# Two 16-bit identity products over the whole array ahead of three matmul families in each step of a delta-rule scan

## Chip, cores and metric

One core of a Trainium2 chip. The metric is the device time of one launch in microseconds, the median of several runs; lower is better.

## The reference, cut to what matters

The network is two layers: gated delta-rule attention, a top-1 mixture of experts, a linear causal attention and a top-2 mixture of experts, each followed by a layer norm of its output added to its input. The input is 2 sequences of 2048 tokens with 128 features. The change touches the first attention alone, and of it the part that runs along the sequence. For each of 4 heads, with chunks of 64 tokens, keys and queries of 16 features and values of 32:

```python
def step(S, xs):
    qc, kc, vc, bc = xs
    kb = kc * bc[:, None]
    A = jnp.tril(kb @ kc.T, -1)
    U = solve_triangular(eye + A, vc * bc[:, None] - kb @ S, lower=True)
    o = qc @ S + jnp.tril(qc @ kc.T) @ U
    return (S + kc.T @ U, o)
```

## The kernel before

Everything is 32-bit float and stays in on-chip memory where it can. The stages run one after the other: projections (`stage_project`), inverses of the small triangles (`stage_invert`), the scan (`stage_delta`), the close of that layer, then the experts, the second attention and its experts. The change is in `stage_delta`.

The scan is re-blocked: a block is 128 tokens of one sequence, cut into `NC` = 4 chunks of `CH` = 32 tokens that lie one under another on the 128 partitions. There are `PER` = 16 blocks in a sequence, and the 2 sequences and 4 heads give `N8` = 8 independent pairs. One step `t` handles block `t` of both sequences for all heads. Its work on TensorE is five families of 32 products (8 pairs by 4 chunks) and four short ones. In a family the product of chunk c reads partitions 32c and up and writes partitions 32c and up (the fourth family 64(c // 2) and up), so that it uses one 32-row strip of the array; consecutive products are on different strips. A 32-bit product stands in the trace as two records, so that a family has 64.

- `first` (L606, through `apply`): the triangle's first inverse `tb[0]` on values and keys, into `psY`. `across` (L626): the other half's coupling, into `psZ`. `second` (L606 again): the inverse `tb[1]` on that, into `psW`. The three solve the triangular system of a step, one step ahead of its use; together they are the solve's three families.
- `against_w` (L645): the solved keys against keys and queries, into `psF`. `with_u` (L656): the solved values against them, into `psK`, two banks used in turn by even and odd steps.
- `scan(t, c)` (L667), four times in a step, one for each chunk c: the state `S`, which the chunk before has left, times the transfer matrices `mq`. It has 8 products (16 records), all in one strip with 16 rows.

ScalarE copies `psY`, `psZ` and the outputs (L711, L715, L719), VectorE forms the remainders `uw` from `psW` (L749), the transfers `mq` from `psF` (L753, L755) and copies the next state from `psK` to `S` (L744) after every `scan`. GpSimd spreads the inverses into `tb` (L596). SyncE's queue fetches `vk_now`, `gk_now`, `kq_now` for the coming step. Semaphores tie all of this together, and TensorE's order is written out by hand in `step`:

```python
first(t + 1); scan(t - 1, 0, 1 - i); against_w(t, i, loads)
scan(t - 1, 1, 1 - i); across(t + 1); scan(t - 1, 2, 1 - i)
with_u(t, i); scan(t - 1, 3, 1 - i); second(t + 1)
```

A hardware loop of `PER // 2 - 1` = 7 rounds calls `step` twice, so there are 14 steps in it. Ahead of the loop a part of the families is issued without scans, and behind it the last block's scans follow one another.

`psY`, `psZ`, `psW`, `psF` each take 384 of the 512 32-bit columns of one bank of the accumulation memory; with the two `psK` of two banks each all eight banks are taken. `ident` is a 128 by 128 identity in 32-bit floats, made by GpSimd in the first stage.

Of the kernel before, what the change touches and what calls it, by code (L numbers as in the profile page):

```python
# [6 lines left out]
F32 = mybir.dt.float32  # L7
U32 = mybir.dt.uint32
I32 = mybir.dt.int32
ALU = mybir.AluOpType  # L10
ACT = mybir.ActivationFunctionType
AX = mybir.AxisListType

P = 128
# [12 lines left out]
RW = DV + DK  # L27
# [76 lines left out]
def stage_project(nc, io, sb):  # L104

    with ExitStack() as st:
# [41 lines left out]
        with nc.Block() as block:  # L148
# [198 lines left out]
            def _(dve):  # L347
# [12 lines left out]
                def normalise(g):  # L360
# [5 lines left out]
                    dve.wait_ge(n_step, g + 1)  # L366
                    nc.vector.tensor_scalar(rn[:, :].bitcast(I32), n2[:, :].bitcast(I32), -0.5, MAGIC, ALU.mult, ALU.add).then_inc(guess, 1)

# [153 lines left out]
def stage_delta(nc, io, sb):  # L522

    N8 = B * H
    with ExitStack() as st:
# [6 lines left out]
        def bank(name, shp):  # L532
            return st.enter_context(nc.psum_tensor(name, shp, F32))
# [6 lines left out]
        y0, zz, uw = (tmp(n, [P, N8 * RW + CH]) for n in ("y0", "zz", "uw"))  # L540
        mq = [tmp(f"mq{i}", [P, N8, RW]) for i in range(2)]
        S = tmp("S", [P, N8 * DV])
        psY, psZ, psW, psF = bank("d_psY", [P, N8, RW]), bank("d_psZ", [P, N8, RW]), bank("d_psW", [P, N8, RW]), bank("d_psF", [P, N8, RW])
        psK = [bank(f"d_psK{i}", [P, 2, 512]) for i in range(2)]

        vk_in, gk_in, y_ps, y_sb, z_ps, z_sb, w_ps, uw_done, f_ps, c_ps, mq_done, s_ps, s_sb, o_done, const, passed = (
# [21 lines left out]
        with nc.Block() as block:  # L568
            @block.sync
            def _(sp):  # L570
                for t in range(PER):
                    if t:
                        sp.wait_ge(y_ps, t)
                    sp.dma_start(vk_now[:, :, :].rearrange("p h c -> p (h c)"), vk[:, t].rearrange("p b h c -> p (b h c)")).then_inc(vk_in, 16)
                    if t:
                        sp.wait_ge(z_ps, t)
                    sp.dma_start(gk_now[:, :, :].rearrange("p h c -> p (h c)"), gk[:, t].rearrange("p b h c -> p (b h c)")).then_inc(gk_in, 16)
                    if t >= 2:
                        sp.wait_ge(c_ps, t - 1)
                    sp.dma_start(kq_now[t % 2][:, :, :].rearrange("p h c -> p (h c)"), kq[:, t].rearrange("p b h c -> p (b h c)")).then_inc(kq_in[t % 2], 16)  # L580
                sp.wait_ge(vk_in, 16 * PER)
                sp.wait_ge(gk_in, 16 * PER)
                for i in range(2):
                    sp.wait_ge(kq_in[i], 16 * PER // 2)
# [14 lines left out]

            @block.tensor  # L600
            def _(pe):
                def apply(i, right, out, done):

                    for bh in range(N8):
                        for c in range(NC):
                            mm = nc.tensor.matmul(out[row(c), bh], tb[i][:, bh // H, bh % H].rearrange("p s i -> p (s i)")[row(c)],  # L606
                                                  right(bh)[row(c)], start=True, stop=True)
                    mm.then_inc(done, 1)

                def first(t, start=False):  # L610
                    pe.wait_ge(vk_in, 16 * t + 16)
                    if not start:
                        pe.wait_ge(y_sb, t)
                    pe.wait_ge(expanded[0], t + 1)
                    pe.sem_inc(passed, 1)
                    apply(0, lambda bh: vk_now[:, bh], psY, y_ps)

                def across(t, start=False):
                    pe.wait_ge(gk_in, 16 * t + 16)
                    pe.wait_ge(y_sb, t + 1)  # L620
                    if not start:
                        pe.wait_ge(z_sb, t)
                    pe.sem_inc(passed, 1)
                    for bh in range(N8):
                        for c in range(NC):
                            mm = nc.tensor.matmul(psZ[row(c), bh], gk_now[key(c), bh], y0[key(c), bh * RW:(bh + 1) * RW], start=True, stop=True)  # L626
                    mm.then_inc(z_ps, 1)

                def second(t, start=False):
                    pe.wait_ge(expanded[1], t + 1)  # L630
                    pe.wait_ge(z_sb, t + 1)
                    if not start:
                        pe.wait_ge(uw_done, t)
                    pe.sem_inc(passed, 1)
                    apply(1, lambda bh: zz[:, bh * RW:(bh + 1) * RW], psW, w_ps)

                def against_w(t, i, loads, start=False):
                    pe.wait_ge(kq_in[i], loads)
                    if not start:
                        pe.wait_ge(mq_done, t)  # L640
                    pe.wait_ge(uw_done, t + 1)
                    pe.sem_inc(passed, 1)
                    for bh in range(N8):
                        for c in range(NC):
                            mm = nc.tensor.matmul(psF[row(c), bh], uw[row(c), bh * RW + DV:bh * RW + DV + CH],  # L645
                                                  kq_now[i][row(c), bh], start=True, stop=True)
                    mm.then_inc(f_ps, 1)

                def with_u(t, i, start=False):

                    if not start:
                        pe.wait_ge(o_done, t)
                        pe.sem_inc(passed, 1)
                    for bh in range(N8):
                        for c in range(NC):
                            mm = nc.tensor.matmul(psK[i][side(c), c % 2, bh * DV:(bh + 1) * DV], kq_now[i][row(c), bh],  # L656
                                                  uw[row(c), bh * RW:bh * RW + DV], start=(bh == 0), stop=False, skip_group_check=True)
                    mm.then_inc(c_ps, 1)

                def scan(t, c, i):  # L660

                    pe.wait_ge(s_sb, NC * t + c + 1)
                    if c == 0:
                        pe.wait_ge(mq_done, t + 1)
                    pe.sem_inc(passed, 1)
                    for bh in range(N8):
                        mm = nc.tensor.matmul(psK[i][side(c), c % 2, bh * DV:(bh + 1) * DV], mq[i][key(c), bh],  # L667
                                              S[key(c), bh * DV:(bh + 1) * DV], start=False, stop=True, skip_group_check=True)
                    mm.then_inc(s_ps, 1)

                def step(t, i, loads):
                    first(t + 1)
                    scan(t - 1, 0, 1 - i)
                    against_w(t, i, loads)
                    scan(t - 1, 1, 1 - i)
                    across(t + 1)
                    scan(t - 1, 2, 1 - i)
                    with_u(t, i)
                    scan(t - 1, 3, 1 - i)
                    second(t + 1)  # L680

                pe.wait_ge(const, 1)
                first(0, True)
                across(0, True)
                second(0, True)
                first(1)
                pe.wait_ge(const, 2)
                against_w(0, 0, 16, True)
                across(1)
                with_u(0, 0, True)  # L690
                second(1)
                with pe.Fori(0, PER // 2 - 1) as m:
                    step(2 * m + 1, 1, 16 * m + 16)
                    step(2 * m + 2, 0, 16 * m + 32)
                t = PER - 1
                scan(t - 1, 0, 0)
                against_w(t, 1, 16 * PER // 2)
                scan(t - 1, 1, 0)
                with_u(t, 1)
                scan(t - 1, 2, 0)  # L700
                scan(t - 1, 3, 0)
                for c in range(NC):
                    scan(t, c, 1)
# [280 lines left out]

XW = D + 2
F16 = mybir.dt.float16
BF16 = mybir.dt.bfloat16
PAIRS = E * (E - 1) // 2
HALF = P // 2
GR = (B * L + PAIRS * (HALF - 1)) // P + 1  # L990
# [19 lines left out]
def stage_single(nc, io, sb, tag, w_in, wa, wb, b2):  # L1010
# [8 lines left out]
    with ExitStack() as st:  # L1019
# [22 lines left out]
        read_at = tmp("read_at", [P, TILES], U32)  # L1042
        tile_no, past, e_of, e_half = tmp("tile_no", [P, 1]), tmp("past", [P, E]), tmp("e_of", [P, 1]), tmp("e_half", [P, 1], BF16)
        pack, words = tmp("pack", [P, WORDS], BF16), tmp("words", [1, WORDS], I32)
        b1_rows = tmp("b1_rows", [E * NF, P])
# [36 lines left out]
        with nc.Block() as block:  # L1082
# [152 lines left out]
            def _(dve):  # L1235
# [63 lines left out]
                def roots(m):  # L1299
                    s = slice(batches[m][0], batches[m][-1] + 1)  # L1300
                    link(v.tensor_scalar(ve[:, s], mv[:, s, 1], EPS, None, ALU.add))
                    link(v.tensor_scalar(rs[:, s].bitcast(I32), ve[:, s].bitcast(I32), -0.5, MAGIC, ALU.mult, ALU.add))
                    newton_dve(v, rs[:, s], nt[:, s], ve[:, s], root, 9 * m)
# [378 lines left out]
def stage_pairs(nc, io, sb, tag, v_in, wac, wb):  # L1682
# [7 lines left out]
    with ExitStack() as st:  # L1690
# [32 lines left out]
        both = tmp("both", [P, 1], BF16)  # L1723
        pack, words = tmp("pack", [P, WORDS], BF16), tmp("words", [1, WORDS], I32)
        row = [tmp(f"row{i}", [P, XW]) for i in range(ROWS)]
# [447 lines left out]
```

## Time and profile before

| | us |
|---|---|
| median of 3 runs | 961.77 |
| lowest, highest | 954.65, 969.89 |
| the profiled execution | 966.13 |
| its span, first to last instruction | 964.4 |
| its mean granted TensorE clock (share of full speed) | 0.747 |
| TensorE matmuls busy in the span | 717.7 (74%) |

The profiled execution is one run of the program, with every instruction recorded. Its rows show the engines apart: PE is TensorE's products and PEld its weight loads. The granted clock is 1.0 at 2.4 GHz and 0.5 at 1.2 GHz; a value between is a mean over a stretch that had both. In a timeline row that merges several instructions, the time is from the start of the first to the end of the last, and the matmuls overlap one another, so the distance between two rows' starts tells more than the length of one. The loop of the scan lies between about 158 and 332 us of the span.

### The profile page before, as it was taken

The page shows a single profiled execution, that of the slowest core. Times are in us where ns is not written, and L with a number is a line of the kernel's source. Part 1 is how long each engine was busy: PE and PEld are TensorE (multiplying, and loading weights), DVE is VectorE, ACT ScalarE, POOL GpSimd, SP SyncE. Part 2 cuts the span into 40 slices and gives each one's busy share as a digit, 9 for nine tenths or more (in the row PEclk, how much of TensorE's full clock was granted, in tenths as well). Part 3 has the DMA queues.
Part 4 walks back from the last instruction along what each step waited for, and adds up shares of the span by engine and source line. Part 5 has one row for each costly group of instructions (what it writes and reads, how often), then busy time and mean ns, then how long its engine had stood idle before and what let it go on. Part 6 is the DMA issues. An engine that isn't in the chain of part 4 may idle for free. (4 is left out here: it accounts for less than half of the span.)

```text
span 964.4 us, 33751 instructions
## 1 busy us (share of the span) xinstructions
PE 717.7 (74%) x13664; PEld 551.4 (57%) x13664; DVE 458.0 (47%) x1364; ACT 349.0 (36%) x823; POOL 309.2 (32%) x503
## 2 busy tenths in 40 slices
PE   5677008999999967639786288899932999989881
PEld 4566007999999956528775045676731444444441
DVE  4574521222222267455556034457548475665753
ACT  5444011222222145416453125345220555455541
POOL 3576211111111021143776634200011344444432
PEclk9876555555555556559999579799765899999996
DMA  3000231111111064074453100000005323332420
GB/s 95 8 13 20 73 114 56 46 44 38 49 44 38 15 188 139 12 156 136 151 164 107 44 24 23 16 4 4 4 1 91 105 84 92 97 93 85 94 77 0
DMA packets 62385, 63.76 MB, mean 66 GB/s; under 512 B 12431, under 2 KB 51902, under 8 KB 62016
## 3 DMA queue, kind: packets, MB, share of 16 engines
q1 hardware_dynamic: 57056, 52.35, 17.8%
q0 software_dynamic: 5216, 9.87, 4.9%
q8 instruction: 75, 1.23, 0.5%
q14 instruction: 38, 0.31, 0.1%
HBM read 20.50 MB, written 11.93 MB: 34 GB/s over the span
## 5 line engine op out<-in xcount | busy, mean ns | idle before, releaser
L667 PE MATMUL d_psK<-S,mq 16*48 16x32 f32 x1024 | 92.0, 259 | 3.0 <-DVE S L744 3.0
L1878 PE MATMUL e_psH<-wac,e_xT 128*64 x184 | 90.0, 612 | 5.3 <-DVE e_up_w L2086 3.6
L1880 PE MATMUL e_psH<-e_up_w,e_xT 128*64 128x512 f32 x184 | 90.1, 613 | 0.0
L667 PEld LDWEIGHTS d_psK<-S,mq 16*48 16x48 f32 x1024 | 84.5, 183 | 8.5 <-issue 3.6
L744 DVE COPY S<-d_psK 16x256 f32<-16x256 f32 x64 | 27.1, 423 | 128.7 <-PE d_psK L667 128.7
L596 POOL TENSOR_TENSOR tb<-tinv,mb 128x128 f32<-128x128 f32 x64 | 24.3, 401 | 154.4 <-PE d_psW L606 141.2
L1823 POOL DMA_INDIRECT e_row<-xe_dram,e_read_at x46 | 44.6, 969 | 88.9 <-DVE spare L2069 66.0
L1828 POOL DMA_INDIRECT out<-spare,e_write_at x46 | 46.6, 1013 | 48.7 <-ACT spare L1955 37.2
L1899 PE MATMUL e_psY<-vb,e_hT 128*64 x368 | 50.2, 279 | 15.4 <-issue 14.1
L719 ACT ACTIVATE spare<-d_psK 32x256 f32<-32x256 f32 x64 | 23.9, 374 | 99.1 <-PE d_psK L667 99.1
L1223 ACT ACTIVATE e_hT<-e_psH,e_b 128x128 f32<-128x128 f32 x156 | 44.6, 368 | 38.0 <-PE e_psH L1179 32.2
L1899 PEld LDWEIGHTS e_psY<-vb,e_hT 128*64 128x64 f32 x368 | 39.0, 137 | 24.6 <-issue 24.6
L1179 PE MATMUL e_psH<-e_xT,e_up_w 128*128 128x128 f32 x312 | 44.4, 287 | 10.5 <-issue 7.9
L1135 POOL DMA_INDIRECT e_row<-xe_dram,e_read_at x39 | 38.7, 993 | 39.5 <-DVE spare L1294 25.1
L1902 PE MATMUL e_psY<-e_down_w,e_hT 128*64 128x128 f32 x368 | 50.3, 280 | 0.0
L606 PE MATMUL d_psY<-vk_now,tb 32*32 32x48 f32 x1024 | 24.5, 276 | 31.1 <-DMA vk_now<-vk 28.9
L1179 PEld LDWEIGHTS e_psH<-e_xT,e_up_w 128*128 128x128 f32 x312 | 39.5, 198 | 13.8 <-issue 10.9
L1609 DVE TENSOR_TENSOR spare<-l_psA,l_tri 128x512 f32<-128x512 f32 x64 | 39.7, 680 | 15.2 <-PE l_psA L1437 15.2
L2062 DVE TENSOR_TENSOR e_h<-e_pre,e_psH 128x512 f32<-128x512 f32 x46 | 31.6, 687 | 31.6 <-issue 18.7
L1878 PEld LDWEIGHTS e_psH<-wac,e_xT 128*64 128x64 f32 x184 | 21.7, 137 | 39.0 <-issue 36.1
L1187 PE MATMUL e_psY<-wb,e_hT 128*128 x312 | 41.9, 277 | 2.8 <-DVE e_y L1292 1.5
L1889 PEld LDWEIGHTS e_psT<-ident,e_h 128*128 128x128 f32 x184 | 19.3, 140 | 39.0 <-issue 27.6
(348 smaller groups left out, 1715.6 us busy)
## 6 DMA issues: line engine op xcount, KB each, us to landing
e_down_w<-vb SPq DMA_DIRECT2D x92, 128.0 KB
e_up_w<-wa SPq DMA_DIRECT2D x39, 256.0 KB
xe_dram<-xe SPq DMA_DIRECT2D x2, 2080.0 KB, 13.5
vk_now<-vk SPq DMA_DIRECT2D x16, 192.0 KB, 2.1
kq_now<-kq SPq DMA_DIRECT2D x16, 192.0 KB, 2.1
outs_dram<-spare SPq DMA_DIRECT2D x39, 64.0 KB
r<-in_L_attn_hidden_states SPq DMA_DIRECT2D x8, 256.0 KB, 4.9
gk_now<-gk SPq DMA_DIRECT2D x16, 128.0 KB, 2.0
```

Of the source, the lines that this page charges most:

```text
L667: mm = nc.tensor.matmul(psK[i][side(c), c % 2, bh * DV:(bh + 1) * DV], mq[i][key(c), bh], S[key(c), bh * DV:(bh + 1) * DV], start=False, s ...
L1135: pool.indirect_dma_start(out=row[g % ROWS][:, :], out_offset=None, in_=x_dram, in_offset=bass.IndirectOffsetOnAxis(ap=read_at[:, g:g + 1] ...
L1179: mm = nc.tensor.matmul(psH[g % 3][:, f], up_w[g % WDEEP][:, f * P:(f + 1) * P], xT[g % 2][:, :], start=True, stop=True)
L1187: mm = nc.tensor.matmul(psY[g % 2][:, 0:D], hT[g % DEEP][:, f], wb[:, bass.ds(who * NF + f, 1)].rearrange("p a d -> p (a d)"), start=(f == ...
L1223: act.activation(hT[g % DEEP][:, f], psH[g % 3][:, f], ACT.Gelu, bias=b1[:, bass.ds(who * NF + f, 1)]).then_inc(h_done, 1)
L1609: v.tensor_tensor(A[pair][:, r].rearrange("p k j l -> p (k j) l"), psA[r][:, :, :].rearrange("p k (j l) -> p (k j) l", l=C), tri[:, :].uns ...
L1823: pool.indirect_dma_start(out=row[g % ROWS][:, :], out_offset=None, in_=x_dram, in_offset=bass.IndirectOffsetOnAxis(ap=read_at[:, g:g + 1] ...
L1828: pool.indirect_dma_start(out=out, out_offset=bass.IndirectOffsetOnAxis(ap=write_at[:, g:g + 1], axis=0), in_=z[:, g], in_offset=None, bou ...
L1878: nc.tensor.matmul(psH[g % 2][0:HALF, j], xT[g % 2][:, 0:HALF], wac[:, bass.ds(who[0][j], 1)].rearrange("p a f -> p (a f)"), start=True, s ...
L1880: mm = nc.tensor.matmul(psH[g % 2][HALF:P, j], xT[g % 2][:, HALF:P], up_w[g % 2][j][:, :], start=True, stop=True)
L1899: nc.tensor.matmul(psY[0:HALF, j], hT[g % 2][:, j, k * P:k * P + HALF], wb[:, bass.ds(who[0][j] * NF + k, 1)].rearrange("p a d -> p (a d)" ...
L1902: mm = nc.tensor.matmul(psY[HALF:P, j], hT[g % 2][:, j, k * P + HALF:(k + 1) * P], down_w[g % DEEP][:, j, k], start=(k == 0), stop=(k == N ...
```

## The change

`psY`, `psZ`, `psW` become views of the first 384 columns of banks that are now declared whole, and the 128 columns behind them are named `rest[0]` to `rest[2]`. Each of the 14 steps issues two products ahead of `first`, two ahead of `across` and two ahead of `second`: stationary and moving operand are both the first 128 16-bit words of every row of `ident` (its bits read as bfloat16), 128 rows by 128 columns, and the output goes to `rest`. Nothing reads it, no semaphore is raised by them and they wait for none. The same tile is both operands. In all 84 products are added, none outside the loop.

```diff
@@ stage_delta
-        psY, psZ, psW, psF = bank("d_psY", [P, N8, RW]), bank("d_psZ", [P, N8, RW]), bank("d_psW", [P, N8, RW]), bank("d_psF", [P, N8, RW])
+        solved_in, crossed_in, second_in = (bank(f"d_ps{n}", [P, 512]) for n in "YZW")
+        psY, psZ, psW = (t[:, 0:N8 * RW].rearrange("p (h c) -> p h c", c=RW) for t in (solved_in, crossed_in, second_in))
+        rest = [t[:, N8 * RW:N8 * RW + P] for t in (solved_in, crossed_in, second_in)]
+        psF = bank("d_psF", [P, N8, RW])
...
             def _(pe):
+                half_words = sb["ident"][:, :].bitcast(BF16)[:, 0:P]
+
+                def full_array(bank):
+
+                    for _ in range(2):
+                        nc.tensor.matmul(bank[:, :], half_words, half_words, start=True, stop=True)
+
...
                 def step(t, i, loads):
+                    full_array(rest[0])
                     first(t + 1)
                     scan(t - 1, 0, 1 - i)
                     against_w(t, i, loads)
                     scan(t - 1, 1, 1 - i)
+                    full_array(rest[1])
                     across(t + 1)
                     scan(t - 1, 2, 1 - i)
                     with_u(t, i)
                     scan(t - 1, 3, 1 - i)
+                    full_array(rest[2])
                     second(t + 1)
```

TensorE's instructions from the end of the code ahead of the loop through one step, in the kernel before. The names are those above; `x32` counts products, and ISA and REGISTER_ALU are semaphore and register work of the engine's sequencer.

```order
L606 MATMUL d_psW<-zz,tb 32x48 x32
L692 UNCONDITIONAL_BRANCH
...
L606 MATMUL d_psY<-vk_now,tb 32x48 x32
...
L667 MATMUL d_psK<-S,mq 48x32 x8
...
L645 MATMUL d_psF<-kq_now,uw 32x48 x32
...
L667 MATMUL d_psK<-S,mq 48x32 x8
L626 MATMUL d_psZ<-y,gk_now 32x48 x32
...
L667 MATMUL d_psK<-S,mq 48x32 x8
L656 MATMUL d_psK<-uw,kq_now 48x32 x32
...
L667 MATMUL d_psK<-S,mq 48x32 x8
L606 MATMUL d_psW<-zz,tb 32x48 x32
...
L606 MATMUL d_psY<-vk_now,tb 32x48 x32
```

The same place in the changed kernel, where all lines from there on have moved by 10 or 11 numbers (L606 is L617, L667 is L678, L656 is L667).

```order
L706 UNCONDITIONAL_BRANCH
L611 MATMUL d_psY<-ident 128x128 x2
...
L617 MATMUL d_psY<-vk_now,tb 32x48 x32
...
L678 MATMUL d_psK<-S,mq 48x32 x8
...
L656 MATMUL d_psF<-kq_now,uw 32x48 x32
...
L678 MATMUL d_psK<-S,mq 48x32 x8
L611 MATMUL d_psZ<-ident 128x128 x2
L637 MATMUL d_psZ<-y,gk_now 32x48 x32
...
L667 MATMUL d_psK<-uw,kq_now 48x32 x32
...
L678 MATMUL d_psK<-S,mq 48x32 x8
L611 MATMUL d_psW<-ident 128x128 x2
L617 MATMUL d_psW<-zz,tb 32x48 x32
```

Nothing changes its place; the pairs on `ident` stand ahead of `psY`, `psZ` and `psW`. The other engines' instructions are as before.

## Rows read from the trace of the kernel before

**Rows 1.** Page, part 2: TensorE's granted clock in 40 slices
```profile
PE   5677008999999967639786288899932999989881
PEclk9876555555555556559999579799765899999996
```

**Rows 2.** Windows: stretch, then busy us (count) of PE, PEld, DVE, ACT, POOL; PEclk, DMA share, GB/s
```profile
200.00:250.00 50.00, 49.56 (x1592) 47.09 (x1594) 11.80 (x29) 10.60 (x25) 6.08 (x16) 0.52 0.12 42
...
450.00:500.00 50.00, 40.92 (x340) 38.24 (x339) 30.87 (x116) 26.96 (x103) 34.22 (x38) 1.00 0.47 143
...
650.00:700.00 50.00, 47.62 (x1469) 35.21 (x1471) 30.18 (x82) 19.46 (x38) 2.36 (x2) 0.88 0.02 4
```

**Rows 3.** Waits of the scan, 145 to 345 us: total us, times, longest
```profile
DVE S L744 <- PE d_psK L667: 128.7, 64, 3.5
...
PE d_psK L667 <- DVE S L744: 3.0, 5, 0.6
```

**Rows 4.** Timeline of one step: start us, length, engine, line, operation, tiles, shapes, count
```profile
219.04 1.50 PE L606 MATMUL d_psW<-zz,tb 32*32 32x48 f32 x64
...
220.35 1.50 PE L606 MATMUL d_psY<-vk_now,tb 32*32 32x48 f32 x64
...
221.78 1.48 PE L667 MATMUL d_psK<-S,mq 16*48 16x32 f32 x16
...
223.20 1.50 PE L645 MATMUL d_psF<-kq_now,uw 32*32 32x48 f32 x64
...
231.32 1.50 PE L606 MATMUL d_psW<-zz,tb 32*32 32x48 f32 x64
```

**Rows 5.** Timeline of the step with a stretch at the high clock
```profile
243.99 1.50 PE L606 MATMUL d_psW<-zz,tb 32*32 32x48 f32 x64
...
245.30 1.51 PE L606 MATMUL d_psY<-vk_now,tb 32*32 32x48 f32 x64
...
246.74 1.24 PE L667 MATMUL d_psK<-S,mq 16*48 16x32 f32 x16
...
247.91 0.88 PE L645 MATMUL d_psF<-kq_now,uw 32*32 32x48 f32 x64
...
248.72 0.90 PE L667 MATMUL d_psK<-S,mq 16*48 16x32 f32 x16
...
249.55 0.88 PE L626 MATMUL d_psZ<-y,gk_now 16*32 16x48 f32 x64
...
253.76 1.50 PE L606 MATMUL d_psW<-zz,tb 32*32 32x48 f32 x64
```

**Rows 6.** Windows of 2 us around it, and around the second one
```profile
244.00:246.00 2.00, 2.00 (x102) 2.00 (x104) 0.86 (x2) 0.38 (x1) 0.39 (x2) 0.50 0.27 98
...
248.00:250.00 2.00, 2.00 (x121) 1.89 (x125) 0.76 (x2) 0.72 (x2) 0.00 (x0) 1.00 0.26 94
320.00:322.00 2.00, 2.00 (x117) 1.89 (x120) 0.72 (x2) 0.67 (x2) 0.00 (x0) 1.00 0.00 0
```

**Rows 7.** Timelines of whole-array products in other stages; L1160's ns min/median/max
```profile
81.19 1.91 PE L248 MATMUL psG<-wall,hT 128*128 128x128 f32 x8
82.89 1.00 PE L258 MATMUL psE<-ident,kqn 128*128 128x128 f32 x4
...
415.91 0.45 PE L1160 MATMUL e_psR<-e_at_col,e_at_pos 128*128 128x39 f16 x8 [6.92 <-DVE e_at_col L1277]
...
L1160 PE MATMUL e_psR<-e_at_col,e_at_pos x32: 201/202/215, 415.9 to 422.3; 128*128 128x39 f16 x32
...
691.44 1.11 PE L1487 MATMUL l_psR<-ident,xe 128*128 128x128 f32 x4
692.48 0.65 PE L1459 MATMUL l_psO<-l_qT,l_S 32*32 32x64 f32 x16
...
697.68 2.08 PE L1479 MATMUL l_psR<-l_wT,l_oT 128*128 128x128 f32 x8
699.68 0.54 PE L1459 MATMUL l_psO<-l_qT,l_S 32*32 32x64 f32 x12
```

More of the change, by code:

```diff
@@ L9 @@
 I32 = mybir.dt.int32
+BF16 = mybir.dt.bfloat16
 ALU = mybir.AluOpType
@@ L986 @@
 F16 = mybir.dt.float16
-BF16 = mybir.dt.bfloat16
 PAIRS = E * (E - 1) // 2
```

## The prediction, made before the changed kernel ran

> **What bounds the kernel now.** I read the page's slices first, then windows of 50 us, then the waits inside the scan, then its timeline. The slices show TensorE nearly always busy between the seventh and the fourteenth of the forty, and a granted clock of 5 tenths in the same slices [rows 1]. The windows say it sharper: from 200 to 250 us TensorE has a product in flight for 49.56 of 50 us at a granted clock of 0.52, while from 450 to 500 us, where every product spans 128 rows, 40.92 busy us go with 1.00, and from 650 to 700 us, with strips of 32 and 64 rows, 47.62 go with 0.88 [rows 2]. So being busy is not what the clock follows here; how much of the array the busy time fills seems to be. No other engine is near its limit in the scan: VectorE works 11.80 of those 50 us [rows 2], and the longest wait is VectorE's for TensorE, 128.7 us, against 3.0 us the other way round [rows 3]. TensorE's order is the bound, and its clock sets the length of each piece. Only that length counts; a faster copy would be worth nothing.
>
> **A step and its pieces.** A step from `second` to `second` takes 231.32 - 219.04 = 12.28 us [rows 4], and one with the loop's branch in it 243.99 - 231.32 = 12.67 us [rows 4, 5]; the mean is 12.47. `second` lasts 220.35 - 219.04 = 1.31 us to the start of `first`, without any hand-off between them, `first` 221.78 - 220.35 = 1.43 and a `scan` 223.20 - 221.78 = 1.42 us [rows 4]. The 16 records of a scan cost as much as the 64 of a family, because all 16 are in one strip.
>
> **What the clock is worth.** There are two stretches at 2.4 GHz in this stage, around 249 and around 321 us [rows 6]. In the first one `against_w` lasts 248.72 - 247.91 = 0.81 us and the scan behind it 249.55 - 248.72 = 0.83 us [rows 5], against 1.43 and 1.42 at 1.2 GHz. The step that holds it takes 253.76 - 243.99 = 9.77 us [rows 5] where its neighbour of the same kind takes 12.28, so a stretch is worth 2.5 us. What TensorE did before the clock rose was `second`, `first` and the start of a scan, in direct succession [rows 5]; the same succession stands in every step, and in twelve of fourteen the clock stayed low. It is therefore near the edge there. What it did before the clock fell again was `against_w`, two scans and `across` [rows 5], which is thin work: two of the four pieces have 16 rows in use in one strip, and `across` has 16 of 32 rows in each.
>
> **What the change adds.** Six products a step, 84 in all, on an engine that never idles; nothing is removed and nothing else moves. Each needs all four strips, and each operand is in place since the first stage, so there is no new wait and no new queue behind one. Their output lies behind the columns that ScalarE and VectorE read, in banks whose last reader is done before the family that follows would be let through anyway.
>
> The streaming part. The nearest rows of a 16-bit product over the whole array are the eight of L1160, with 39 columns, at a low clock: 0.45 us for eight, of which the last one's own length is 0.20 (its median, nearly all of it latency that the others hide), so 0.25 / 7 = 0.036 us each [rows 7]. That is one column for each cycle of 1.2 GHz (39 / 1.2 = 0.033), loads included. For 128 columns it is 0.107 us, 0.21 us a pair, 0.64 us a step.
>
> The switching part. A product over the whole array can't start while a strip is still streaming, and the strips can't while it is. Eight 32-bit products of 128 columns in a row start 82.89 - 81.19 = 1.70 us apart at 1.2 GHz, 0.213 each [rows 7]. Eight such between two groups of strips take 699.68 - 697.68 = 2.00 us, so 0.30 more, and four take 692.48 - 691.44 = 1.04 us, 0.19 more than 0.85 [rows 7]. Ahead of `across` and `second` a hand-off between a scan and a family is paid already, so I take the smaller one there, 0.21 + 0.19 = 0.40 us a pair. At the seam from `second` to `first` none is paid now, and 0.30 would be the nearer row; but part of that excess is a 32-bit load of 128 columns, which a 16-bit load doesn't have. I take 0.40 there as well. That gives 1.20 us a step and 14 x 1.20 = 16.8 us. The low end is streaming alone, 14 x 0.64 = 9.0 us. The high end takes 0.30 at all three and another 0.12 at the seam (1.43 - 1.31, the hand-off that it hasn't got today): 3 x 0.51 + 0.12 = 1.65 us a step, 23.1 us. Below nothing this part can't go, as TensorE has no idle time for it to fall into.
>
> **What it may give back.** The pairs put 128 rows in use for 0.64 us of a step of 13.7 us, under 5% of its time. They stand on both sides of `second` and ahead of `first`, just where the clock has risen twice, which makes a rise likelier; they also lengthen that succession and the whole step by a tenth, which thins the rest. Once risen, the clock meets `against_w`, scans and `across` as before, with one pair in them, 0.11 us long at the high clock. I see nothing there that would hold it up, so each rise should again be worth some 2.5 us and no more. With a number of rises between none and six against the two of before, this term runs from +5 to -10 us; I take two, hence 0.
>
> The sum is made against the profiled execution, 966.13 us (span 964.4, and 1.7 around it): 966.1 + 16.8 = 983, so a step of 13.7 us on the mean. That run lies 4.4 us over the median of the runs shown; on the median's scale the forecast is 961.8 + 16.8 = 978.6 us.
>
> **Two rules of the Trainium skill.** The trace has 49.56 busy us of 50 at a granted clock of 0.52 [rows 2]. The Trainium skill, TensorE: Matmul & The Clock Gate, section "Why this matters for your kernels", asks to keep TensorE continuously busy, without gaps, to have the fast clock. The trace doesn't agree here: there are no gaps, and the clock is low. By that rule the added pairs could do nothing to the clock, since the engine is busy already, and the sum would stay at 978.6.
>
> L1160's eight products, loads included, came 0.036 us apart [rows 7]. The same page, section "Weight-path perf modes — Fast Weight Load (FWL) and DoubleRow", says that weights of 128 columns that aren't 32-bit are loaded several at a time. The trace agrees, as 128 columns at one a cycle would have taken longer than 39. By the rule the switches would be cheaper than those of the 32-bit rows, which pulls the sum toward its low end of 970.8.
>
> **The rivals.**
>
> The clock is held (faster). Place: the whole loop. If what counts in the chip is weighted so that a full-array product weighs far more than a strip's, the pairs, at most three pieces apart, keep the clock up from the first step on. For it: wherever products span 128 rows it is at 1.00 [rows 2], and the work is near the edge. Against it: 5% of the time is little, and the fall came at thin work [rows 5]. A step is then 9 pieces of 0.82 us, 3 pairs of 0.20 and 0.2 for the branch, 8.2 us; 14 x (12.47 - 8.2) = 60 us less, 902 us; held for half of the steps, about 930. It decides as soon as the clock outlasts `across`. Chance 0.12.
>
> One rise in every step (faster or equal). The pairs lift the clock each time at `second` and `first`, and it falls again at the thin work. Twelve more stretches at 2.5 us are 30 us, less 16.8 for the pairs: 949 us. For it: the place. Against it: a stretch shifts what follows, and the second one came six steps later. Chance 0.15.
>
> The switches cost their high end and the rises are lost, since a longer step dilutes `second` and `first` (slower by over 2%): 961.8 + 23.1 + 5 = 990 us. For it: the seam between `second` and `first` is the only one without a hand-off, and exactly there the succession is cut. Against it: the cheap 16-bit load. Chance 0.17.
>
> The pairs cost streaming alone, at unchanged rises: 970.8 us, within 2%. Chance 0.08. That the pairs don't reach the chip as written has no row for it: they stand in the order of TensorE's instructions.
>
> **How the numbers follow.** The forecast, 978.6 us, has 0.48, with a range of its own from 968 to 987. A measurement of this kernel can tell about 2%, 19 us, from no change: under 942.5 is faster, over 981.0 slower. Faster: the first rival whole and a third of the second, 0.17. Slower: the third rival and 0.17 of the forecast's 0.48, as 978.6 lies close under the bound: 0.34. Within 2%: 0.49. The range is to leave out at most 2 in 10: upward 990, downward 930, which leaves out the clock that is held throughout.
>
> **What would show it.** In the profile after: the pairs as records of 128 by 128 in 16 bits, 84 of them; steps of some 13.7 us between the starts of `second`; a granted clock of 0.50 to 0.56 in windows of the loop; families still 1.3 to 1.4 us; DVE waiting for the scans as before. It would be wrong if the clock in the loop is well over 0.6, if steps at 1.2 GHz are under 13.1 or over 14.2 us, or if TensorE waits for VectorE or ScalarE, which at the high clock alone could happen.

## The result and the profile after

| | us |
|---|---|
| changed kernel, median of 10 runs | 1015.27 (1010.14 to 1030.17) |
| kernel before, median of 10 runs | 963.37 (954.65 to 969.89) |
| ratio | 1.054, 95% interval 1.0489 to 1.0591 |
| the changed kernel's profiled execution | 1003.68, span 1000.7, mean clock 0.739 |

The change makes the kernel slower by 52 us, three times what was forecast and outside the range. Runs of the changed kernel also lie further apart than those of the kernel before, and the profiled execution is faster than all ten of them.

The page of the changed kernel: TensorE's slices and clock, then the queue that brings instructions (packets, MB, share of the DMA engines).

```profile
PE   5766029779997996754887348899962798989882
PEclk9886555555555556556999657889975799999995
...
q8 instruction: 102, 1.67, 0.7%
```

The same queue in the kernel before, a row of its page:

```profile
q8 instruction: 75, 1.23, 0.5%
```

The clock reads as before in the scan's slices [rows 1], so it was neither held nor lost. But the busy digits have holes of 7 and 6 now where there were only nines, and 27 more packets of code were fetched. 1.67 MB in 102 packets is 16 KB each. The DMA view, from 180 to 320 us, tells when they came: in the kernel before it has no row of that queue at all, and in the changed kernel

```profile
q8 instruction: 23, 0.38, 1.2%
```

The window that answers to the first of [rows 2]:

```profile
200.00:250.00 50.00, 43.57 (x1326) 39.01 (x1325) 9.82 (x24) 8.44 (x20) 4.88 (x13) 0.53 0.13 42
```

TensorE is busy for 43.57 us where it was for 49.56, at 0.53 instead of 0.52. It has become idle for 6.4 of 50 us, and the waits in the scan (145 to 385 us) tell for what:

```profile
DVE S L758 <- PE d_psK L678: 159.7, 64, 9.8
...
PE d_psY L611 <- issue: 13.1, 3, 4.5
PE d_psY L617 <- issue: 6.7, 4, 2.4
```

"Issue" is time in which the engine waited for nothing that the profile shows. Three times it is some 4.4 us long, ahead of the pair that opens a round of the hardware loop, and then some 2 us in the middle of the family behind it. The timeline has the place, the loop's first branch back:

```profile
181.98 0.39 PE L611 MATMUL d_psW<-ident 128*128 128x128 bf16 x2
182.30 1.50 PE L617 MATMUL d_psW<-zz,tb 32*32 32x48 f32 x64
188.10 0.37 PE L611 MATMUL d_psY<-ident 128*128 128x128 bf16 x2 [4.30 <-issue]
188.57 0.69 PE L617 MATMUL d_psY<-vk_now,tb 32*32 32x48 f32 x20
191.62 0.63 PE L617 MATMUL d_psY<-vk_now,tb 32*32 32x48 f32 x21 [2.35 <-issue]
```

From `second` to the next pair is 5.80 us where a seam without a branch takes 1.44 (below). Of the six branches back three look like this; the others pass without such a hole. A step that has none, from `second` to `second`, and the start of the next `second` behind it, with a branch between that doesn't stall:

```profile
261.53 1.50 PE L617 MATMUL d_psW<-zz,tb 32*32 32x48 f32 x64
262.97 0.39 PE L611 MATMUL d_psY<-ident 128*128 128x128 bf16 x2
263.29 1.50 PE L617 MATMUL d_psY<-vk_now,tb 32*32 32x48 f32 x64
...
268.99 0.39 PE L611 MATMUL d_psZ<-ident 128*128 128x128 bf16 x2
269.31 1.50 PE L637 MATMUL d_psZ<-y,gk_now 16*32 16x48 f32 x64
...
274.91 1.50 PE L617 MATMUL d_psW<-zz,tb 32*32 32x48 f32 x64
...
288.40 1.50 PE L617 MATMUL d_psW<-zz,tb 32*32 32x48 f32 x64
```

The first takes 274.91 - 261.53 = 13.38 us, 1.10 more than the 12.28 of [rows 4]. A pair holds its place for 0.32 us (269.31 - 268.99, 263.29 - 262.97), and the seam from `second` to `first`, 1.31 us before, is now 263.29 - 261.53 = 1.76, so 0.45 there. That makes 14 x 1.10 = 15.4 us. A step with a branch takes 288.40 - 274.91 = 13.49 us (13.47 in another), where [rows 4, 5] have 12.67, so it grows by 0.80 only: part of what the branch cost before is no longer seen beside a pair. In the loop the pairs cost 8 x 1.10 + 6 x 0.80 = 13.6 us.

The three steps with a stall take 20.61, 20.00 and 20.25 us, 20.4 us together over the 13.47 of a step whose branch doesn't stall. And the two stretches at 2.4 GHz are worth less than before. The first one, from `second` to `second`:

```profile
236.28 1.50 PE L617 MATMUL d_psW<-zz,tb 32*32 32x48 f32 x64
...
241.33 0.37 PE L656 MATMUL d_psF<-kq_now,uw 32*32 32x48 f32 x15 [0.27 <-issue]
...
242.68 1.29 PE L637 MATMUL d_psZ<-y,gk_now 16*32 16x48 f32 x64
...
248.06 1.50 PE L617 MATMUL d_psW<-zz,tb 32*32 32x48 f32 x64
```

That is 11.78 us, 1.60 less than 13.38; the other step with a stretch takes 11.94, 1.44 less. Before it was 2.51 twice [rows 4, 5], so 2.0 us are lost. Both have a hole of 0.3 us in the midst of `against_w`, and `across`, 0.88 us long in [rows 5], takes 1.29 us here. Pairs, stalls and this are 13.6 + 20.4 + 2.0 = 36.0 of the 36.3 us by which the span grew.

### The profile page after: what moved, and what is told of

Its sections match the earlier page's. It is cut to its first block and busy times, and to the rows that moved or that the text cites. A ratio compares the mean times of both kernels' runs of the same rounds, so it can differ in the third digit from the quotient of the medians.

```text
span 1000.7 us, 33926 instructions
## 1 busy us (share of the span) xinstructions
PE 735.2 (73%) x13748; PEld 558.4 (56%) x13748; DVE 457.9 (46%) x1364; ACT 348.4 (35%) x823; POOL 309.4 (31%) x503
## 3 DMA queue, kind: packets, MB, share of 16 engines
q8 instruction: 102, 1.67, 0.7%
## 5 line engine op out<-in xcount | busy, mean ns | idle before, releaser
L678 PE MATMUL d_psK<-S,mq 16*48 16x32 f32 x1024 | 92.2, 260 | 3.0 <-DVE S L758 3.0
L678 PEld LDWEIGHTS d_psK<-S,mq 16*48 16x48 f32 x1024 | 84.8, 184 | 8.6 <-issue 3.6
L617 PE MATMUL d_psY<-vk_now,tb 32*32 32x48 f32 x1024 | 25.4, 275 | 35.8 <-DMA vk_now<-vk 28.7
L1192 PEld LDWEIGHTS e_psH<-e_xT,e_up_w 128*128 128x128 f32 x312 | 39.5, 198 | 13.9 <-issue 7.5
L1622 DVE TENSOR_TENSOR spare<-l_psA,l_tri 128x512 f32<-128x512 f32 x64 | 39.7, 681 | 13.9 <-PE l_psA L1450 11.5
L617 PEld LDWEIGHTS d_psY<-vk_now,tb 32*32 32x32 f32 x1024 | 21.9, 161 | 39.9 <-issue 39.9
```

The source lines that it names most:

```text
L1192: mm = nc.tensor.matmul(psH[g % 3][:, f], up_w[g % WDEEP][:, f * P:(f + 1) * P], xT[g % 2][:, :], start=True, stop=True)
L1622: v.tensor_tensor(A[pair][:, r].rearrange("p k j l -> p (k j) l"), psA[r][:, :, :].rearrange("p k (j l) -> p (k j) l", l=C), tri[:, :].uns ...
```

## Experiments

Two theories at first. F: what costs is the fetching of TensorE's own code. The loop has 1536 records of products and loads in a round (2 steps, 5 x 64 + 4 x 16 products each, and as many loads), and the change adds 24 instructions, 12 products and 12 loads. At the branch back the loop's head is no longer there and must be fetched again. S: the products over the whole array cost more than their rows show, by draining the array. Every kernel was timed in turn with the kernel before, whose median was 960.9 to 963.1 us in the three batches; the ratios go by the partner of the same batch.

| run | median us | ratio to before (95%) | long stalls in its trace | code packets on q8 |
|---|---|---|---|---|
| e1_after_unrolled | 982.16 | 1.0185 (1.0125 to 1.0245) | none | 113 |
| e2_after_tiny | 996.76 | 1.0318 (1.0248 to 1.0389) | 4 | 111 |
| e3_after_moved | 980.26 | 1.0132 (1.0048 to 1.0215) | none | 76 |
| e4_before_moved | 999.03 | 1.0359 (1.0298 to 1.0419) | 4 | 111 |
| e5_before_unrolled | 966.77 | 1.0043 (1.0000 to 1.0087) | none | 112 |
| e6_seam_unrolled | 969.52 | 1.0075 (1.0025 to 1.0125) | none | 112 |
| e7_heavy_unrolled | 989.17 | 1.0261 (1.0188 to 1.0333) | none | 116 |
| e8_changed_again | 1015.98 | 1.0579 (1.0486 to 1.0672) | 4 | 111 |
| e9_before_moved_far | 963.15 | 1.0005 (0.9972 to 1.0038) | none | 76 |
| e10_after_moved_near | 1028.97 | 1.0714 (1.0668 to 1.0760) | 6 | 130 |
| e11_one_each | 979.04 | 1.0222 (1.0150 to 1.0295) | 1 | 84 |
| e12_seam_looped | 946.00 | 0.9798 (0.9758 to 0.9839) | none | 75 |

"Long" is over 3 us without a product at a branch back; the count is that of the profiled execution.

### The branch taken away: e1 and e5

```diff
-                with pe.Fori(0, PER // 2 - 1) as m:
+                for m in range(PER // 2 - 1):
                     step(2 * m + 1, 1, 16 * m + 16)
```

e1 is the changed kernel, e5 the kernel before, each with this edit.

> The changed kernel with the hardware loop written out as 14 steps, the 84 products included; the computation is whole. Theory F (code fetch at the loop's branch): the stalls of 4.3 and 2.1 us behind the branch are gone and only the pairs are left. In the changed kernel's trace a pair lengthens its place by 0.32, 0.33 and 0.45 us, so 14 x 1.10 = 15.4 us, less 1.2 us for six branches of 0.2 us: about 977 us, 1.5% over the kernel before, with instruction packets spread evenly through the scan. Rival S (the full-array products themselves are what costs, by draining the array): the time stays near 1010 to 1015 us.

> The kernel before with its hardware loop written out as 14 steps; the computation is whole. Theory F: six branches at 0.2 to 0.4 us go, nothing else changes, since the kernel before has no long stall: 959 to 963 us. It is also the right partner of the changed kernel written out (982.2 us): their difference should be the pairs' cost, 15 to 20 us. If the loop's branch costs the kernel before more than its trace shows: 945 to 955 us.

Measured 982.16 us, 5 over what was expected, and 966.77 us. The 33 us between e1 and the changed kernel are gone with the branch, though every product is still there; S falls. The difference of the two, 15.4 us, is the 14 x 1.10 us that the timeline gave, though not so exactly as it looks: the trace of e5 has four stretches at 2.4 GHz and that of e1 two, and each has holes of its own. e5 is a little slower than the kernel before (3.6 us, and the interval just reaches zero), above what either theory expected: code must now be fetched all along the scan (35 packets between 180 and 320 us, and 112 against 75 in all), and its trace has a few holes of 1.1 to 1.3 us in TensorE that the looped kernel hasn't:

```profile
PE d_psZ L626 <- issue: 2.5, 2, 1.3
PE d_psK L667 <- issue: 1.5, 2, 1.1
```

### The code kept, the array work taken away: e2

```diff
-                        nc.tensor.matmul(bank[:, :], half_words, half_words, start=True, stop=True)
+                        nc.tensor.matmul(bank[0:32, 0:1], half_words[0:32, 0:32], half_words[0:32, 0:1], start=True, stop=True)
```

> The changed kernel with each added product cut to 32 rows, 32 columns and one moving column, so that the loop has exactly the same number of instructions and the array is hardly occupied; the computation is whole. Theory F: the stalls stay, three to six per run at about 6.5 us, and only the 15 us of the pairs go: 985 to 1000 us. Rival S: no full-array product, no cost: 960 to 966 us.

Measured 996.76 us, with four long stalls. Almost no array work was added here, yet 34 us over the kernel before: this is the code's share, nearly by itself: a tiny pair at each place still takes 0.11 us of a step (12.39 against 12.28), 1.5 us in all. The waits of its scan:

```profile
PE d_psY L611 <- issue: 18.6, 4, 5.1
PE d_psY L617 <- issue: 10.1, 11, 2.1
```

The 18.5 us from here to the changed kernel are near the pairs' share again, but no measure of it, as the number of stalls differs from run to run: with four stalls each, the profiled executions of e2 and e8 are 1004.34 and 1012.0 us, 7.7 apart.

### The loop moved: e3, e4, e9 and e10

TensorE is idle ahead of the scan, and products of one column issued there cost nothing but code, so that the loop stands further on. e3 and e10 do it with the changed kernel, 64 and 23 products (128 and 46 instructions); e9 and e4 with the kernel before, 64 and 23.

```diff
+                for _ in range(64):
+                    nc.tensor.matmul(psF[0:32, 0, 0:1], half_words[0:32, 0:32], half_words[0:32, 0:1], start=True, stop=True)
                 pe.wait_ge(const, 1)
                 first(0, True)
```

> The changed kernel with 64 one-column products (128 instructions) issued ahead of the stage's first wait, while TensorE is idle: the loop is the same and stands 128 instructions further on in TensorE's code. The computation is whole. Theory F, in the form that it depends on where the loop lies against the 16 KB packets in which code arrives: no stall at the branch, no instruction packets in the loop after its first round, about 978 us. If only the loop's length counts, or by rival S: unchanged, 1005 to 1020 us.

> The kernel before with 23 one-column products (46 instructions) ahead of the stage's first wait, none in the loop; the computation is whole. Theory F with placement: the loop of the kernel before, 24 instructions a round shorter, now ends past the same place as that of the changed kernel, and stalls at the branch appear, 3 to 6 of about 6.5 us: 980 to 1003 us. If only the loop's length counts, or by rival S: 960 to 966 us, no stall.

> The kernel before with 64 one-column products (128 instructions) ahead of the stage's first wait, where 46 instructions brought stalls; the computation is whole. Theory F with placement: what counts is where the loop lies against the 16 KB packets (256 instructions of 64 bytes); at 128 the loop of the kernel before lies well inside, so no long stall, 12 or fewer instruction packets less than the stalling kernels, 959 to 967 us. Rival (any added code ahead of the loop brings stalls, or more of it more of them): 995 us or more.

> The changed kernel with 23 one-column products (46 instructions) ahead of the stage's first wait, where 128 took the stalls away; the computation is whole. Theory F with placement: further past the same edge, stalls at four to six of the six branches, 1008 to 1025 us. Rival (any move away from the original place is good for this kernel): about 978 us.

All four came out as theory F with placement said, e10 with 4 us more than the upper end of its range, and e9 with 35 packets of code fewer than e4. Moving the changed kernel's loop by 128 instructions gives 980.26 us, with 76 code packets, as few as the kernel before. Moving the loop of the kernel before by 46, with nothing added inside, gives 999.03 us. Its timeline at a branch back has one hole of 7.4 us, of another form since no pair opens the round:

```profile
212.76 1.50 PE L609 MATMUL d_psW<-zz,tb 32*32 32x48 f32 x64
221.63 1.50 PE L609 MATMUL d_psY<-vk_now,tb 32*32 32x48 f32 x64 [7.36 <-issue]
```

In e10 every branch back stalls, in two parts and each of the six times. One of them, and then the waits of the whole loop:

```profile
220.84 0.26 PE L611 MATMUL d_psY<-ident 128*128 128x128 bf16 x1 [4.32 <-issue]
223.69 0.27 PE L611 MATMUL d_psY<-ident 128*128 128x128 bf16 x1 [2.60 <-issue]
```

```profile
PE d_psY L611 <- issue: 40.3, 12, 4.5
```

So it is neither the loop's length alone nor the products, but where its two ends lie in the code. Set out by how many instructions the loop's end stands behind that of the kernel before: +0 no long stall, +8 (e12) none, +12 (e11) one, +24 (the changed kernel, e8, e2) three or four, +46 (e4) four, +70 (e10) six, +128 (e9) and +152 (e3) none. The packets of code between 180 and 320 us go with it: 0 to 2 in the looped kernels without a long stall, 9 with one, 23 with three, 27 with four (e2, e4 and e8 alike) and with six

```profile
q8 instruction: 38, 0.62, 2.0%
```

What rule sets the edges in the code, these runs don't say.

### The changed kernel once more: e8

> The changed kernel once more, unaltered, for a second trace. Theory F: its time and the number of long stalls at the branch go together. The first trace had three stalls (each 4.3 and 2 us, some 6.4 together) at 1003.68 us; a run at 1010 should have four, one at 1016 five, one at 1023 to 1030 six. Rival: as many stalls at another time.

The profiled execution took 1012.0 us and had four long stalls, with the first one's three at 1003.68 and e10's six at 1028.78. From the first to the last of these are 25.1 us for three stalls more, 8.4 us each, but not all of it is stalls. A step with a stall takes 20.00 to 20.96 us in the three traces, where one with a branch alone takes 13.47: 6.5 to 7.5 us a stall, with holes of 6.5 to 7. By their steps, e10's six cost 42.7 us and the first trace's three 20.4, so 22.3 of the 25.1; of the rest, a part is that e10's scan has one stretch at 2.4 GHz and not two. The first trace less its stalls is 983.3 us, as e1 and e3 measured. The spread of the changed kernel's runs is then at least in part the number of branches that stall, which differs from run to run.

### Half of it: e11

```diff
-                    for _ in range(2):
+                    for _ in range(1):
```

> The changed kernel with one product instead of two at each place, so that the loop grows by 12 instructions and not 24; the computation is whole. Theory F: the loop ends 12 instructions earlier, on the near side of the edge that the changed kernel only just passes (it stalled at three and four of six branches in the two traces), so none or few stalls: 971 to 980 us without one, the pair's 1.10 us a step being then about 0.8. If the edge lies deeper than 12 instructions back: stalls as in the changed kernel and 1000 to 1012 us.

979.04 us, one long stall in the profiled execution (975.45 us) and six stretches at 2.4 GHz. The edge is soft: twelve instructions less remove most of the stalls and not all.

### What the pairs do to the clock: e6, e7 and e12

e6 and e12 keep only the pair ahead of `first`, e6 written out and e12 in the loop; e7 is written out with 10, 16 and 16 products at the three places.

```diff
                 def step(t, i, loads):
                     full_array(rest[0])
                     first(t + 1)
...
-                    full_array(rest[1])
                     across(t + 1)
...
-                    full_array(rest[2])
                     second(t + 1)
```

> The changed kernel written out, with the pair ahead of first alone and the other two pairs left out; the computation is whole. By the changed kernel's rows a pair at the seam costs 0.45 us, so 14 x 0.45 = 6.3 us over the kernel before written out, if the clock rises as seldom as before. Rival C (the pair at the seam lifts the clock in more steps, each rise worth 2.5 us, and the other pairs are only cost): 5 to 10 rises in the scan and 945 to 960 us.

> The changed kernel written out, with 10 products ahead of first and 16 ahead of across and of second instead of 2 each (588 in all); the computation is whole. Theory W (the clock follows how many rows of the array are at work, and two products a place are too few to matter): now the clock stays at 2.4 GHz through most of the scan; a step is 9 pieces of 0.82 us, 42 products of 0.056 and some 0.6 of switches, 10.3 us against 12.47: 14 x 2.2 = 30 us less if it is held throughout, 930 to 955 us with the steps until it catches. Rival B (such products don't count for the clock): a granted clock of 0.5 and 42 x 0.107 = 4.5 us more in each step, some 1030 us.

> The changed kernel, its loop kept, with the pair ahead of first alone (8 instructions a round more than before); the computation is whole. Theory F: no long stall, and as in the kernel written out a pair at the seam nearly pays for itself by more rises of the clock: 962 to 971 us, not under the kernel before. If it beats the kernel before: under 955 us.

In e7, with many such products, the clock is at its high level far more often. Its window from 200 to 250 us:

```profile
200.00:250.00 50.00, 46.11 (x1569) 42.36 (x1560) 10.41 (x26) 9.86 (x23) 5.32 (x14) 0.77 0.13 42
```

0.77 instead of 0.52, so half the time at 2.4 GHz, but not held, and 989.17 us instead of the 930 to 955 expected. A step still sees both levels, and 3.9 of the 50 us are holes again. One that stands at a step's `across` ends at 219.14:

```profile
219.14 0.62 PE L637 MATMUL d_psZ<-y,gk_now 16*32 16x48 f32 x39 [0.70 <-issue]
```

e12 is the surprise: 946.00 us, faster than the kernel before (960.88 in its batch) by 2.0% (1.6 to 2.4), where no gain was expected and the rival, under 955 us, came true. The loop from 200 to 300 us, then 2 us pieces of two steps in succession:

```profile
200.00:250.00 50.00, 49.99 (x1720) 46.76 (x1720) 12.93 (x32) 11.59 (x27) 6.08 (x16) 0.60 0.13 45
250.00:300.00 50.00, 50.00 (x1916) 46.34 (x1916) 14.32 (x35) 12.82 (x30) 7.60 (x20) 0.67 0.15 53
```

```profile
234.00:236.00 2.00, 2.00 (x125) 1.90 (x123) 0.77 (x2) 0.71 (x2) 0.00 (x0) 1.00 0.27 98
238.00:240.00 2.00, 2.00 (x57) 1.94 (x54) 0.03 (x1) 0.03 (x1) 0.00 (x0) 0.50 0.02 7
244.00:246.00 2.00, 2.00 (x108) 1.85 (x110) 0.58 (x2) 0.53 (x2) 0.00 (x0) 1.00 0.27 98
```

```profile
239.86 1.50 PE L617 MATMUL d_psW<-zz,tb 32*32 32x48 f32 x64
241.30 0.39 PE L611 MATMUL d_psY<-ident 128*128 128x128 bf16 x2
241.62 1.50 PE L617 MATMUL d_psY<-vk_now,tb 32*32 32x48 f32 x64
244.09 0.88 PE L656 MATMUL d_psF<-kq_now,uw 32*32 32x48 f32 x64
...
250.08 1.50 PE L617 MATMUL d_psW<-zz,tb 32*32 32x48 f32 x64
```

The clock rises in step after step, each time over `against_w` and what follows it, and falls again before the step's end. A step takes 250.08 - 239.86 = 10.22 us instead of 12.28. There are ten such stretches in the profiled execution's scan, nine of them in a row. At 2.5 us each, eight more than before are 20 us, less 14 x 0.45 = 6.3 for the pairs: 14 us. From the scan's first `second` to its last the traces have 166.2 us against 180.1, 13.9 less; the medians are 15 apart. Written out (e6) the same pair gives only seven, and 969.52 us, where 5 to 10 of them were to bring 945 to 960; code fetches and their holes may break the succession there, which is not shown. With all three pairs the traces have one to three in the scan (e10 one, changed kernel, e8 and e1 two, e3 three), with one product at each of the three places six (e11), and with no pair one to four (e4 one, kernel before and e9 two, e5 four). So the number varies by itself, but ten stands well apart. Whether that is because the step is then longer by another 0.65 us, or because of where the other pairs stand, these runs don't separate.

## Why the prediction was wrong

**What bounds the kernel.** Right, and still so where no stall is: TensorE's order sets the time, VectorE and ScalarE have room.

**The pairs' own cost.** Right in kind and near in size. 1.20 us a step was forecast and 1.10 measured: 0.32 instead of 0.40 ahead of `across` and `second`, 0.45 instead of 0.40 at the seam. As 14 steps, 15.4 us against 16.8; with the 0.80 us of the six steps that hold a branch, 13.6.

**What the clock gives back.** Right in number for the change as made: two stretches in the scan, as before. In size it was a little off: they were taken to be worth 2.5 us each and gave 1.60 and 1.44, so the term that was put at 0 cost 2.0 us. The reasoning behind it was too narrow, though. The rival with a rise in every step was given 0.15 and rejected because a stretch shifts what follows; with the pair at the seam alone (e12), just that is seen in ten of fourteen steps. With the other two pairs as well it is gone, and why is open.

**The step that failed** is the first sentence of the part on what the change adds: "nothing is removed and nothing else moves", with "no new queue behind one". The code itself moves. 24 instructions more in a loop of over 1536 shift its end to where the branch back has to wait for code, at three and four of six branches in the two traces of this kernel, 6.5 to 7.5 us each, so 20.4 of the 36.3 us in the first. By the medians it is some 33 us (e1 against the changed kernel), and no rival had it; the four that were named all dealt with the array and the clock, and the range of 930 to 990 us had no room for it. e3 and e1, the same products without the stalls, measured 980.26 and 982.16 us, where 978.6 was forecast. The profile before didn't give it away: the holes at the same branches are 0.2 us there, and the instruction queue brings nothing between 180 and 320 us. But no row of the prediction looked at that queue, and the loop's place in the code was not asked about.

There was a page that bears on it. The Trainium skill, Runtime: NRT & Kernel Launch, section "Instruction fetch mechanics", says that TensorE's instruction memory holds 2048 instructions, is refilled in blocks of 16 KiB, and that a taken branch whose target isn't at hand stalls until it is fetched. The traces agree in kind, with 16 KB a packet and holes of 4.3 and 2 us at the branch. The same section also says that the target has to lie within a window of two blocks; there the traces differ, as the kernel before goes round a loop of over 1536 instructions without a packet. The measurement decides.

**The last estimates.** Steps at 1.2 GHz were to be 13.1 to 14.2 us and are 13.4; the clock in the loop 0.50 to 0.56 and is 0.53 in the window above. The time was wrong with every one of these right. Issue time at the branch wasn't on the list of what to look for.

## What to carry to other kernels

A hardware loop with long code can be tipped over into stalls by a few instructions more, as the one here was, with over 1536 in a round and 24 more: before adding or moving instructions in or ahead of it, look at the instruction queue's packets inside the loop and at the idle time behind the branch, and when a change costs more than its instructions do, move the loop by some idle instructions to see whether it is the place. Test an edit with several parts one part at a time; here one pair of three gains 2.0%, and the three together lose 1.3 to 1.9% even without the stalls.

## What the runs showed of the hardware that was not expected

- The place of a loop in the code is worth 49 us here: the changed kernel takes 980.26 us moved by 128 instructions and 1028.97 us moved by 46.
- Whether a branch stalls differs between rounds of one execution and between executions near the edge (three and four of six in two traces of the same kernel); further past it, in e10, all six stalled.
- Written out, the same instructions make the kernel before 3.6 us slower (e5 to its partner, 0.43%, interval 0 to 0.87%, so barely clear of nothing), with holes of about 1 us in TensorE, although its trace has four stretches at 2.4 GHz and the looped one two.
- The branches that stall go with packets of code inside the loop: none in the kernel before, 23, 27 and 38 between 180 and 320 us with three, four and six stalls.
- With one pair of whole-array products a step, ahead of `first`, the clock is at 2.4 GHz for about a third of the step in ten steps of fourteen (e12), where the kernel before has two such steps.
